# Gated-delta heads of a six-part decoder: query, key and value projections as three float32r products each, with the weights split once for a pair of heads

## The chip, the cores and the metric

One Trainium2 chip, one of its cores. The metric is the device time of one execution in microseconds (us), as the median of several runs. Engines are called PE (TensorE), DVE (VectorE), ACT (ScalarE), POOL (GpSimd) and SP (the engine that issues all DMAs here). PEld is PE's loading of the stationary operand.

## What is computed

A decoder of two blocks on x of 4 x 256 tokens by 256, float32. The change lies in the first part alone, the gated delta rule with 16 key heads and 32 value heads of 128. Reduced to what matters:

```python
qkvz = (x @ W_qkvz).reshape(B, T, HK, 2 * DK + 2 * VR * DV)
q, k, v_pre, z_pre = split(qkvz)
mixed = transpose(concat(q, k, v_pre))
q, k, v = split(silu(causal_conv(mixed, conv_w, taps=4)))
q, k = l2norm(q) * DK ** -0.5, l2norm(k)
M = strict_lower((k * beta) @ k.T * decay)
Tinv = inverse(eye + M)
u, w = Tinv @ (v * beta), Tinv @ (k * beta * exp(g))
...
og = rms_norm(o * silu(z)) * norm_w
x = x + og.reshape(B, T, -1) @ W_out
```

After it come a cross attention, a mixture-of-experts feed-forward, a latent attention, a second cross attention and a quantised feed-forward. None of them is touched.

## The kernel before, in words

The program is a sequence of stages. `constants` loads x, `delta_vectors` (L266) normalises x, makes its transpose xnT, the decays and the gates, and also loads the first head's four weight blocks (`load_front_weights`, L261). `delta_heads` (L369) then runs the 16 heads.

A head h needs a query, a key and two value projections, each 256 channels deep. Because of the reshape in the reference, the query and key blocks of weights serve four heads and the value block serves two; `w_in[0..2]` are the three blocks of 128x2x512, and `w_in[3]` is the block of the gate z. PE makes a projection in two fills (`fill`, L569), each of one PSUM bank: fills 0 and 1 are the key, 2 and 3 the query, 4 to 7 the two values. A fill is two float32 matmuls of 512 columns (L585), which the trace shows as two records each. Their stationary operand is x, taken from `quarters` (x sorted into quarters of the tokens) or from `xqk`, a dense copy of one quarter that DVE makes for each head (`head_numbers`, L883, L886).

The fills go through a ring of two PSUM banks (`front`). ACT takes a full bank out with four copies into `padded` (`unpack`, L743, L751) and with that gives it back. DVE then runs the four taps of the convolution (`conv`, L876 to L880), ACT a SiLU, POOL the squares of key and query (L1103), and PE their sums over channels (F_SS, L593).

The heads are overlapped by hand. In the body of head s, each engine's program reads in the order written:

- PE: products KK and KQ of head s, transposes of v, fills 0 to 5 of the next head, then the end of the previous head (`end`, L613: transposes of the normalised output, L619, and the product with `w_out`, L631), fills 6 and 7, the gate projection z (`fill_z`, L609), then the solve of head s with its many 128x128 products, F_SS of the next head in between.
- DVE: copies for the next head, masks of KK and KQ (L1001, L1005), output scale of the previous head (L975, L978), M (L1016), then convolutions, the 15 steps of a 16x16 inverse (L1035, L1037), more convolutions, the decay exponents (L964, L968) and the outputs.
- POOL: a power for the output norm (L1119), the four products `at` (L1137), the two products `ufac` of the previous head's output (L1126; its tile is printed as d_L2T), which PE's transposes at L619 wait for, then the squares of the next head.
- SP: loads of the decay rows (`load_g_rows`) into `g_row`, the moves of the 16x16 blocks through DRAM, then at L555 and behind it `w_out`, the z block and, every head, the three blocks for the head after next (`load_w`).

Heads 0, 1, 14 and 15 are written out; heads 2 to 13 are a loop of six turns over pairs (`loop`, L492), in which head 2p+1 of one turn is followed by the loop's edge and head 2p+2.

The feed-forward stages behind already use products of split values: `three` (L1174 to L1179) adds high by high, high by low and low by high, as float32r matmuls.

Of the kernel before, what the change touches and what calls it, by code (L numbers as in the profile page):

```python
# [260 lines left out]
def load_front_weights(sp, K, h, sem):  # L261
    for to, source in front_weights(K, h):
        sp.dma_start(to, source).then_inc(sem, 16)


def delta_vectors(nc, K):  # L266
# [4 lines left out]
    with ExitStack() as ctx:  # L271
# [20 lines left out]
        def _(sp):  # L292
# [4 lines left out]
            load_front_weights(sp, K, 0, front_in)  # L297
# [3 lines left out]
            sp.wait_ge(front_in, 64)  # L301
# [67 lines left out]
def delta_heads(nc, K):  # L369
# [34 lines left out]
    with ExitStack() as ctx:  # L404
        t = Tools(nc, ctx, "d_")
        w_in = K["w_in"]
        quarters = t.sb("quarters", [P, KC, 4, B, T // 4])
        xqk = t.sb("xqk", [P, KC, B * T // 4])
# [21 lines left out]
        g_row = t.sb("g_row", [P, NC, VR, B * P])  # L430
        kd = [t.sb(f"kd{a}", [P, B * P]) for a in range(VR)]
        vpp = [t.sb(f"vpp{g}", [P, B * P]) for g in range(NG)]
        E = [t.sb(f"E{g}", [P, B * P]) for g in range(NG)]
        M_all = t.sb("M", [P, NG, B * P])
        M = [M_all[:, g, :] for g in range(NG)]
        squared = [t.sb(f"squared{g}", [P, B * P]) for g in range(NG)]
# [16 lines left out]
        sq = [squared[0:2], squared[2:4]]  # L453
# [11 lines left out]
         u_ready, u_sq, f_part, f_pow, f_ready, uf_ready, dve_sem, taps_in, dve_first, x_ready) = (  # L465
# [5 lines left out]
                "f_ready", "uf_ready", "dve", "taps_in", "dve_first", "x_ready"))  # L471
# [5 lines left out]
        zero_block = TdT_all[:, :, :].rearrange("p g (b t) -> p (g b) t", b=B)[0:SUB, :, SUB:2 * SUB]  # L477
        tokens4 = lambda a, c, b: a[:, b * T + c * P:b * T + (c + 1) * P]
# [29 lines left out]
        def _(sp):  # L508
            def load_w(h):

                for to, source in list(front_weights(K, h))[:3]:
                    sp.dma_start(to, source).then_inc(w_loaded, 16)
# [6 lines left out]
            def load_g_rows(h):  # L519
                one = K["g_rows"][0:1, :]  # L520
                for c in range(NC):
                    rows = bass.AP(tensor=one.tensor, offset=one.offset + h * (VR * NT * P) + c * (B * P),
                                   ap=[[0, P], [NT * P, VR], [1, B * P]])
                    sp.dma_start(g_row[:, c, :, :], rows).then_inc(g_loaded, 16)

            def first():
                sp.dma_start(taps[:, :, :, :], K["conv_w"].rearrange("p (h j k) -> p h j k", j=4, k=TAPS)
                             ).then_inc(taps_in, 16)
                sp.dma_start(normw[:, :], K["norm_w"].rearrange("(p o) -> p o", o=1)).then_inc(taps_in, 16)
                load_g_rows(0)  # L530
                front.wait_full(sp, Step(0, 0), 7)
                load_w(1)

            def body(s, more, prev):
                h = s.pair * 2 + s.parity
                if more:
                    sp.wait_ge(e_raw, s.count(NG, NG))
                    load_g_rows(h + 1)

# [28 lines left out]
        def _(pe):  # L568
            def fill(s, f):  # L569
# [4 lines left out]
                if f == 0:  # L574
                    if not s.is_first():
                        pe.wait_ge(w_loaded, s.count(48, 0))
                    pe.wait_ge(x_ready, s.count(1, 1))
                if f < 8:
                    j = f // 2
                    for k in range(KC):  # L580

                        two = slice((f % 2) * P, (f % 2 + 1) * P)
                        own = xqk[:, k, two] if j < 2 else quarters[:, k, 2 * p + j - 2, :, :].rearrange(
                            "p b t -> p (b t)")[:, two]
                        last = pe.matmul(bank[:, :], own, w_in[min(j, 2)][:, k, :],  # L585
                                         start=(k == 0), stop=(k == KC - 1))
# [82 lines left out]
            def first():  # L669
                pe.wait_ge(setup, 7)  # L670
# [71 lines left out]
        def _(act):  # L742
# [24 lines left out]

            def first():
                act.wait_ge(setup, 7)
# [49 lines left out]
            def body(s, more, prev):  # L819
# [16 lines left out]
                for pair in range(2):  # L836
# [1859 lines left out]
```

## Time and profile before

| | |
|---|---|
| median of 3 runs | 2376.45 us (2374.7 to 2379.55) |
| profiled execution, own time | 2367.67 us |
| its span, first to last instruction | 2366.0 us |
| PE busy | 2136.8 us, 90% |
| DVE, ACT, POOL busy | 1455.2, 1207.1, 557.1 us |
| delta heads, first projection to last output product | 36.5 to 1404.7 us |
| mean granted PE clock | 0.902 of full speed |

The timeline of an engine lists its instructions in order of time, runs of like ones merged; the number in brackets is the time the engine stood idle before, and what ended it. The list of waits adds up who waited for whom. The granted clock is 1.0 at 2.4 GHz and 0.5 at 1.2 GHz. Matmuls are pipelined, so a record's length is more than the distance to the next one; steps are read from one start to the next.

### The profile page before, as it was taken

What the parts mean: (1) busy time and instruction counts of PE and PEld (TensorE: products, weight loads), DVE (VectorE), ACT (ScalarE), POOL (GpSimd) and SP (SyncE); (2) the same over time, 40 slices, a digit from 0 to 9 for tenths busy, and PEclk for the clock granted to TensorE, in tenths of its full rate; (3) what the DMA queues carried; (4) which work ended last, traced back from release to release, by engine and by line L of the source; (5) the groups of instructions that cost most, each with busy time, mean ns of one, the idle gap of its engine ahead of it and who ended that gap; (6) DMA issues with size and microseconds to landing.
All of it is one profiled execution on the core that took longest, in us unless ns stands there. A gap on an engine that the chain in (4) does not pass through costs nothing. (4 is left out here: it accounts for less than half of the span.)

```text
span 2366.0 us, 37382 instructions
## 1 busy us (share of the span) xinstructions
PE 2136.8 (90%) x13108; PEld 1726.4 (73%) x13108; DVE 1455.2 (62%) x2701; ACT 1207.1 (51%) x2713; POOL 557.1 (24%) x330
## 2 busy tenths in 40 slices
PE   4799999999999999999999874999879998699977
PEld 2589779878978977897798763788756665366646
DVE  5756865775686677668767425655456665644443
ACT  4365666566665656656666442333235553333332
POOL 0332322333233233423323211000034432200010
PEclk8799999999999999999999886999989998655569
DMA  3212211211221121122111100211011111520010
GB/s 100 61 28 60 47 28 57 65 29 44 61 48 27 59 65 20 54 60 49 29 55 21 16 12 8 75 47 51 2 31 27 27 27 32 162 52 1 1 40 18
DMA packets 183200, 100.26 MB, mean 42 GB/s; under 512 B 120741, under 2 KB 158631, under 8 KB 183017
## 3 DMA queue, kind: packets, MB, share of 16 engines
q1 hardware_dynamic: 183016, 97.91, 16.0%
q8 instruction: 104, 1.70, 0.3%
q14 instruction: 80, 0.65, 0.1%
HBM read 84.10 MB, written 11.67 MB: 40 GB/s over the span
## 5 line engine op out<-in xcount | busy, mean ns | idle before, releaser
L751 ACT ACTIVATE d_padded<-d_f 64x256 f32<-64x256 f32 x512 | 193.9, 379 | 217.6 <-PE d_f L585 209.8
L784 ACT ACTIVATE d_KX<-d_y 128x512 f32<-128x512 f32 x256 | 152.9, 597 | 141.4 <-PE d_y L647 141.4
L1119 POOL TENSOR_TENSOR d_fb<-d_fb,k_minus_half 128x8 f32<-128x8 f32 x32 | 53.7, 1677 | 488.4 <-DVE d_fb L978 488.4
L2317 DVE TENSOR_REDUCE y_nmax<-y_s 128x4 f32<-128x1024 f32 x64 | 78.3, 1224 | 109.4 <-PE y_s L2128 109.4
L1103 POOL TENSOR_TENSOR d_squared<-d_kT 128x512 f32<-128x512 f32 x32 | 50.5, 1597 | 350.8 <-ACT d_kT L759 350.8
L1137 POOL TENSOR_TENSOR d_at<-d_E,d_KX 128x512 f32<-128x512 f32 x64 | 121.6, 1928 | 4.9 <-DVE d_KX L1005 4.9
L631 PE MATMUL d_w<-d_w_out,d_ogT 128*128 128x256 f32 x512 | 117.6, 389 | 0.6
L609 PE MATMUL d_f<-a_w_z,k_xnT 128*128 128x256 f32 x512 | 116.0, 385 | 1.6 <-ACT d_padded L751 1.5
L585 PE MATMUL d_f<-a_w_v,d_quarters 128*128 128x512 f32 x256 | 116.9, 600 | 0.0
L609 PEld LDWEIGHTS d_f<-a_w_z,k_xnT 128*128 128x128 f32 x512 | 94.8, 190 | 28.9 <-ACT d_padded L751 12.3
L631 PEld LDWEIGHTS d_w<-d_w_out,d_ogT 128*128 128x128 f32 x512 | 98.8, 195 | 16.2 <-issue 2.7
L1056 DVE TENSOR_TENSOR d_nLT<-d_w,d_z 128x512 f32<-128x512 f32 x32 | 22.1, 692 | 125.1 <-PE d_w L640 124.5
L1126 POOL TENSOR_TENSOR d_L2T<-d_nLT,d_fo 128x512 f32<-128x512 f32 x64 | 92.6, 1467 | 5.8 <-DVE d_fo L983 5.8
L878 DVE SCALAR_TENSOR_TENSOR d_vT<-d_padded,d_tap,d_vT 128x1024 f32<-128x1024 f32 x64 | 92.1, 1439 | 2.3
L1078 DVE TENSOR_TENSOR d_nLT<-d_w,d_nL 128x512 f32<-128x512 f32 x32 | 22.0, 687 | 114.9 <-PE d_w L640 114.9
L585 PEld LDWEIGHTS d_f<-a_w_v,d_quarters 128*128 128x128 f32 x256 | 45.7, 189 | 61.7 <-issue 37.3
L803 ACT ACTIVATE d_junk<-d_nLT 128x128 f32<-128x128 f32 x256 | 79.0, 309 | 12.4 <-issue 2.6
L1967 POOL TENSOR_TENSOR l_e<-l_e,l_inv 128x512 f32<-128x512 f32 (+1 forms) x32 | 46.9, 1466 | 143.8 <-DVE l_inv L1931 137.3
L2153 PE MATMUL y_t<-y_qs,y_ks 24*128 24x256 f32 x256 | 77.7, 455 | 1.2 <-ACT y_whole L2253 0.7
L647 PE MATMUL d_y<-d_vpp,d_TdT 128*128 128x128 f32 x512 | 76.9, 313 | 0.7 <-issue 0.7
L640 PE MATMUL d_w<-d_TdT,d_M 128*128 128x128 f32 x512 | 68.8, 278 | 6.8 <-DMA d_TdT<-scr_t 6.8
L2156 PE MATMUL y_t<-y_max_row,y_ones_r 2*128 2x256 f32 x256 | 74.3, 410 | 0.0
(429 smaller groups left out, 5887.5 us busy)
## 6 DMA issues: line engine op xcount, KB each, us to landing
d_g_row<-g_rows SPq DMA_DIRECT2D x32, 512.0 KB, 4.5
a_w_k<-W_qkvz SPq DMA_DIRECT2D x16, 512.0 KB, 4.8
a_w_q<-W_qkvz SPq DMA_DIRECT2D x16, 512.0 KB, 5.6
a_w_v<-W_qkvz SPq DMA_DIRECT2D x16, 512.0 KB, 7.1
a_w_z<-W_qkvz SPq DMA_DIRECT2D x16, 256.0 KB, 3.4
d_w_out<-W_out SPq DMA_DIRECT2D x16, 256.0 KB, 2.8
f_w<-W1T SPq DMA_DIRECT2D x22, 128.0 KB, 2.2
f_w<-W3T SPq DMA_DIRECT2D x22, 128.0 KB, 2.3
```

Of the source, the lines that this page charges most:

```text
L585: last = pe.matmul(bank[:, :], own, w_in[min(j, 2)][:, k, :], start=(k == 0), stop=(k == KC - 1))
L609: last = pe.matmul(front.bank(s, f)[:, i * 256:(i + 1) * 256], xnT[:, k, columns(2 * j + i)], w_in[3][:, k, :], start=(k == 0), stop=(k == ...
L631: last = pe.matmul(work.bank(s, base + YO + j)[:, i * 256:(i + 1) * 256], unit(ogT[2 * c + a], b), w_out[:, a, :], start=(a == 0), stop=(a ...
L647: last = pe.matmul(unit(ybank[a], b), unit(lhsT, b), unit(rhs, b), start=(e % 4 == 0 and b == 0), stop=False, skip_group_check=True)
L751: last = act.activation(padded[j % NCB][64 * half:64 * (half + 1), 2 * (f % 2) + i, TAPS - 1:], front.bank(s, f)[64 * i:64 * (i + 1), half ...
L784: act.activation(out[:, :], ybank[a][:, :], ACT.Copy).then_inc(y_read[a], 1)
L803: last = act.activation(junk[:, :], unit(usil[g], b), ACT.Square, accum_out=ssu[:, g % 2, m:m + 1])
L878: link(dve.scalar_tensor_tensor(out=y, in0=src[:, :, k:k + T], scalar=w[:, j, k:k + 1], in1=y, op0=ALU.mult, op1=ALU.add))
L1126: pool.tensor_tensor(tile4(ufac[g]), tile4(usil[g]), col4(fo[:, g % 2, :], g // 2), ALU.mult).then_inc(uf_ready, 1)
L1137: pool.tensor_tensor(at[g][:, :], E[g][:, :], KQm[c][:, :], ALU.mult).then_inc(at_ready, 1)
L2153: pe.matmul(bank[:, ck * T:(ck + 1) * T], group(ks, j, ROWS)[:, s, b * T + ck * P:b * T + (ck + 1) * P], group(qs, j, ROWS)[:, s, b * T:(b ...
L2317: dve.tensor_reduce(nmax[n % 2][:, 2 * u:2 * u + 2, :].rearrange("p j c -> p (j c)"), score[u][:, :].rearrange("p (i k) -> p i k", k=T), A ...
```

## The change

x and the three weight blocks are split into a high part, rounded to float32r, and a low part, the rest. Each float32 matmul of the fills becomes three float32r matmuls through `three`. The high parts of the weights (`wh`) are made by ACT (`high_weights`), the low parts by DVE in place of the loaded block (`low_weights`), once for a pair of heads; both stand in the body of the even head, for the next pair. The blocks now go from W_qkvz to a scratch tensor `scr_w` in DRAM (`stage_w`) and from there into SBUF (`load_w`), once a pair. For the first pair this happens at the start of `delta_heads`; `delta_vectors` loads the z block alone.

To make room, `g_row` and `squared` go: the decay rows are loaded straight into E, once M and `at` have read the old E, and the squares are written into KX, so POOL waits for `m_ready` and `at_ready` ahead of them. DVE makes two copies `xqk` a head, of the high and the low part.

```diff
@@ delta_vectors, SP
-            load_front_weights(sp, K, 0, front_in)
+            to, source = list(front_weights(K, 0))[3]
+            sp.dma_start(to, source).then_inc(front_in, 16)
...
-            sp.wait_ge(front_in, 64)
+            sp.wait_ge(front_in, 16)
@@ delta_heads, SP
+            def stage_w(s, h):
+                sp.wait_ge(w_loaded, s.pair * 48 + 48)
+                for j, (_, source) in enumerate(list(front_weights(K, h))[:3]):
+                    sp.dma_start(K["scr_w"][j].rearrange("(k p) n -> p k n", p=P), source).then_inc(w_staged, 16)
+            def load_w(count):
+                sp.wait_ge(w_staged, count)
+                for j in range(3):
+                    sp.dma_start(w_in[j][:, :, :], K["scr_w"][j].rearrange("(k p) n -> p k n", p=P)).then_inc(w_loaded, 16)
@@ SP, first
+                for j, (_, source) in enumerate(list(front_weights(K, 0))[:3]):
+                    sp.dma_start(K["scr_w"][j].rearrange("(k p) n -> p k n", p=P), source).then_inc(w_staged, 16)
+                load_w(48)
                 load_g_rows(0)
-                front.wait_full(sp, Step(0, 0), 7)
-                load_w(1)
@@ SP, body
-                if more:
-                    sp.wait_ge(e_raw, s.count(NG, NG))
-                    load_g_rows(h + 1)
+                if s.parity == 0 and not (isinstance(h, int) and h + 2 >= HK):
+                    stage_w(s, h + 2)
...
+                if more:
+                    sp.wait_ge(at_ready, s.count(NG, NG))
+                    load_g_rows(h + 1)
                 sp.wait_ge(sub_done, s.count(1, 1))
...
                 sp.dma_start(w_out[:, :, :], W_out[:, h, :, :]).then_inc(wo_loaded, 16)
+                if s.parity == 0 and not (isinstance(h, int) and h + 2 >= HK):
+                    load_w(s.pair * 48 + 96)
                 if more:
                     load_late(h + 1)
-                    if not (isinstance(h, int) and h + 2 >= HK):
-                        load_w(h + 2)
@@ PE, fill
-                    if not s.is_first():
-                        pe.wait_ge(w_loaded, s.count(48, 0))
+                    pe.wait_ge(w_lo, s.pair * 3 + 3)
...
-                        last = pe.matmul(bank[:, :], own, w_in[min(j, 2)][:, k, :],
-                                         start=(k == 0), stop=(k == KC - 1))
+                        weights = [w[min(j, 2)][:, k, :] for w in (wh, wl)]
+                        last = three(pe, bank[:, :], own, weights, k == 0, k == KC - 1)
@@ ACT
+            def high_weights(pair):
+                act.wait_ge(w_loaded, 48 if pair is None else pair * 48 + 96)
+                for j in range(3):
+                    act.activation(wh[j][:, :, :], w_in[j][:, :, :], ACT.Copy).then_inc(w_hi, 1)
@@ ACT, body, behind the last L2T and ahead of solve(s, 0)
+                if p == 0 and not (isinstance(s.pair, int) and s.pair == END):
+                    high_weights(s.pair)
@@ DVE, head_numbers
-                dve.tensor_copy(xqk[:, :, :], quarters[:, :, h % 4, :, :].rearrange("p k b t -> p k (b t)")
-                                ).then_inc(x_ready, 1)
+                for part, of in zip(xqk, quarters):
+                    last = dve.tensor_copy(part[:, :, :], of[:, :, h % 4, :, :].rearrange("p k b t -> p k (b t)"))
+                last.then_inc(x_ready, 1)
@@ DVE
+            def low_weights(pair):
+                for j in range(3):
+                    dve.wait_ge(w_hi, j + 1 if pair is None else pair * 3 + (4 + j))
+                    dve.tensor_tensor(wl[j], w_in[j][:, :, :], wh[j][:, :, :], ALU.subtract).then_inc(w_lo, 1)
@@ DVE, body, behind output_scaled(s, 0)
+                if p == 0 and not (isinstance(s.pair, int) and s.pair == END):
+                    low_weights(s.pair)
@@ POOL, body
                 if more:
+                    pool.wait_ge(m_ready, s.count(NG, NG))
+                    pool.wait_ge(at_ready, s.count(NG, NG))
                     square(nxt, 0)
```

Three places in the order of the instructions. The first is SP from the front stage to the first head. Before:

```order
L263 DMA a_w_k<-W_qkvz 128x2x512
L263 DMA a_w_q<-W_qkvz 128x2x512
L263 DMA a_w_v<-W_qkvz 128x2x512
L263 DMA a_w_z<-W_qkvz 128x2x256
L299 DMA g_rows<-v_rows 128x2x128
L271 UNCONDITIONAL_BRANCH
L507 UNCONDITIONAL_BRANCH
L527 DMA d_taps<-conv_w 128x256
L529 DMA d_normw<-norm_w 128x1
L524 DMA d_g_row<-g_rows 128x2x512 x2
```

And now:

```order
L293 DMA a_w_z<-W_qkvz 128x2x256
L295 DMA g_rows<-v_rows 128x2x128
L266 UNCONDITIONAL_BRANCH
L507 UNCONDITIONAL_BRANCH
L534 DMA d_taps<-conv_w 128x256
L536 DMA d_normw<-norm_w 128x1
L538 DMA scr_w<-W_qkvz 128x2x512 x3
L519 DMA a_w_k<-scr_w 128x2x512
L519 DMA a_w_q<-scr_w 128x2x512
L519 DMA a_w_v<-scr_w 128x2x512
L531 DMA d_E<-g_rows 128x2x512 x2
```

The key, query and value blocks have moved from the front stage to behind the start of `delta_heads`, and there are two rounds of them, with the decay rows behind both.

The second is DVE at the start of `delta_heads`, between the clearing of its tiles and the first decay exponents. Before:

```order
L936 COPY d_quarters<-k_xnT 128x4x4x64 x2
L940 MEMSET d_inv 128x16
L943 MEMSET d_w 128x1 x4
L886 COPY d_xqk<-d_quarters 128x512
L888 COPY d_tap<-d_taps 128x16
L889 COPY d_sv<-a_vec 128x64
L964 TENSOR_TENSOR d_E<-d_g_row,d_sv 128x512 x4
```

And now, where ACT has made the high quarters before:

```order
L964 TENSOR_TENSOR d_quarters<-k_xnT,d_quarters 128x4x4x64 x2
L953 TENSOR_TENSOR a_w_k<-a_w_k,d_wh 128x1024
L953 TENSOR_TENSOR a_w_q<-a_w_q,d_wh 128x1024
L953 TENSOR_TENSOR a_w_v<-a_w_v,d_wh 128x1024
L970 MEMSET d_inv 128x16
L973 MEMSET d_w 128x1 x4
L907 COPY d_xqk<-d_quarters 128x512 x2
L909 COPY d_tap<-d_taps 128x16
L910 COPY d_sv<-a_vec 128x64
L994 TENSOR_TENSOR d_E<-d_E,d_sv 128x512 x4
```

Three subtractions now stand ahead of the copy that the first fill waits for.

The third is PE in a body, around the end of the previous head. Before:

```order
L585 MATMUL d_f<-a_w_v,d_quarters 128x512 x4
L619 MATMUL d_w<-k_ident,d_L2T 128x128 x16
L631 MATMUL d_w<-d_w_out,d_ogT 128x256 x16
L585 MATMUL d_f<-a_w_v,d_quarters 128x512 x4
L609 MATMUL d_f<-a_w_z,k_xnT 128x256 x16
```

And now, with the last matmul of fill 5 and the first of fill 6 as three products each:

```order
L1211 MATMUL d_f<-d_wh,d_quarters 128x512
L1212 MATMUL d_f<-a_w_v,d_quarters 128x512
L1213 MATMUL d_f<-d_wh,d_quarters 128x512
L627 MATMUL d_w<-k_ident,d_L2T 128x128 x16
L639 MATMUL d_w<-d_w_out,d_ogT 128x256 x16
L1211 MATMUL d_f<-d_wh,d_quarters 128x512
L1212 MATMUL d_f<-a_w_v,d_quarters 128x512
L1213 MATMUL d_f<-d_wh,d_quarters 128x512
```

The order is the same; one matmul has become three, and the transposes and the output product stand where they stood.

## Rows read from the trace of the kernel before

**Rows 1.** Page, part 1: busy us of each engine, share of the span, instructions.
```profile
PE 2136.8 (90%) x13108; PEld 1726.4 (73%) x13108; DVE 1455.2 (62%) x2701; ACT 1207.1 (51%) x2713; POOL 557.1 (24%) x330
```

**Rows 2.** Timeline of PE in head 7: start, length, instruction, [idle before].
```profile
661.00 3.60 PE L585 MATMUL d_f<-a_w_k,d_xqk 128*128 128x512 f32 x8
...
671.68 1.47 PE L619 MATMUL d_w<-k_ident,d_L2T 128*128 128x128 f32 x12
674.29 0.66 PE L619 MATMUL d_w<-k_ident,d_L2T 128*128 128x128 f32 x4 [1.13 <-POOL d_L2T L1126]
674.99 7.14 PE L631 MATMUL d_w<-d_w_out,d_ogT 128*128 128x256 f32 x32
681.97 3.60 PE L585 MATMUL d_f<-a_w_v,d_quarters 128*128 128x512 f32 x8
685.57 7.27 PE L609 MATMUL d_f<-a_w_z,k_xnT 128*128 128x256 f32 x32
```

**Rows 3.** Timeline of POOL in head 7.
```profile
660.81 1.68 POOL L1119 TENSOR_TENSOR d_fb<-d_fb,k_minus_half 128x8 f32<-128x8 f32 x1 [12.50 <-DVE d_fb L978]
662.46 7.81 POOL L1137 TENSOR_TENSOR d_at<-d_E,d_KX 128x512 f32<-128x512 f32 x4
670.24 4.00 POOL L1126 TENSOR_TENSOR d_L2T<-d_nLT,d_fo 128x512 f32<-128x512 f32 x2
```

**Rows 4.** Waits from 150 to 1300 us: total us, times, longest us.
```profile
PE d_w L619 <- POOL d_L2T L1126: 15.6, 14, 1.2
...
PE d_w L685 <- DVE d_KX L1001: 5.0, 9, 0.6
```

**Rows 5.** Timeline of PE in the feed-forward stage, two products of `three`.
```profile
1542.72 0.40 PE L1177 MATMUL f_r<-e_xh,f_wh 128*128 128x512 f32 x1
1542.95 0.39 PE L1178 MATMUL f_r<-e_xl,f_wh 128*128 128x512 f32 x1
```

**Rows 6.** Timeline of ACT in heads 0, 6 and 7.
```profile
53.35 1.55 ACT L751 ACTIVATE d_padded<-d_f 64x256 f32<-64x256 f32 x4 [0.36 <-PE d_f L585]
...
627.70 0.60 ACT L784 ACTIVATE d_KX<-d_y 128x512 f32<-128x512 f32 x1 [2.92 <-PE d_y L647]
...
662.92 1.55 ACT L751 ACTIVATE d_padded<-d_f 64x256 f32<-64x256 f32 x4 [3.00 <-PE d_f L585]
...
683.97 3.19 ACT L751 ACTIVATE d_padded<-d_f 64x256 f32<-64x256 f32 x8 [8.08 <-PE d_f L585]
```

**Rows 7.** Timeline of DVE, end of head 6 and start of head 7.
```profile
653.36 0.69 DVE L1078 TENSOR_TENSOR d_nLT<-d_w,d_nL 128x512 f32<-128x512 f32 x1 [7.17 <-PE d_w L640]
...
657.23 0.42 DVE L886 COPY d_xqk<-d_quarters 128x512 f32 x1
```

**Rows 8.** Timeline of SP at the start of the heads and in head 7.
```profile
32.75 0.94 SPq L524 DMA_DIRECT2D d_g_row<-g_rows  x2
...
685.26 3.77 SPq L551 DMA_DIRECT2D d_TdT<-scr_t  x8
```

**Rows 9.** Timeline of PE in head 0 and at two of the loop's five edges.
```profile
36.51 5.94 PE L585 MATMUL d_f<-a_w_k,d_xqk 128*128 128x512 f32 x8 [7.29 <-DVE d_xqk L886]
...
573.68 3.60 PE L640 MATMUL d_w<-d_kT 128*128 128x128 f32 x16 [2.23 <-issue]
...
905.98 2.05 PE L640 MATMUL d_w<-d_kT 128*128 128x128 f32 x16 [2.18 <-issue]
```

**Rows 10.** One stretch: busy us (instructions) per engine, granted clock, DMA share, GB/s.
```profile
573.60:577.00 3.40, 3.32 (x15) 3.32 (x16) 1.72 (x5) 2.90 (x15) 0.00 (x0) 0.51 0.05 10
```

**Rows 11.** DMA issues, KB each, us to landing: up to 90 us, then whole span.
```profile
a_w_v<-W_qkvz SPq DMA_DIRECT2D x2, 512.0 KB, 5.7
...
scr_s<-y_khl SPq DMA_DIRECT2D x3, 512.0 KB, 16.7
```

**Rows 12.** Groups by shape: count, busy us, mean ns, idle before.
```profile
L759 ACT ACTIVATE d_vT<-d_vT 128x1024 f32<-128x1024 f32 x32 | 33.6, 1048 | 2.7 <-DVE d_vT L880 2.7
```

**Rows 13.** One line's durations in ns: min, median, max, first and last start.
```profile
L1602 DVE TENSOR_TENSOR f_wl<-f_w,f_wh x22: 945/947/948, 1481.2 to 1666.9; 128x768 fp32r<-128x768 f32 x22
```

More of the change, by code:

```diff
@@ L406, in delta_heads @@
         w_in = K["w_in"]
-        quarters = t.sb("quarters", [P, KC, 4, B, T // 4])
-        xqk = t.sb("xqk", [P, KC, B * T // 4])
+        quarters = [t.sb(f"quarters{i}", [P, KC, 4, B, T // 4], F32R) for i in range(2)]
+        xqk = [t.sb(f"xqk{i}", [P, KC, B * T // 4], F32R) for i in range(2)]
+        wh = [t.sb(f"wh{j}", [P, KC, width], F32R) for j, width in enumerate((2 * T, 2 * T, 2 * T))]
+        wl = [w[:, :, :].bitcast(F32R) for w in w_in[0:3]]
         w_out = t.sb("w_out", [P, VR, DIM])
@@ L429, in delta_heads @@
         fo = t.sb("fo", [P, VR, NT])
-        g_row = t.sb("g_row", [P, NC, VR, B * P])
         kd = [t.sb(f"kd{a}", [P, B * P]) for a in range(VR)]
         vpp = [t.sb(f"vpp{g}", [P, B * P]) for g in range(NG)]
-        E = [t.sb(f"E{g}", [P, B * P]) for g in range(NG)]
+        E_all = t.sb("E", [P, NG, B * P])
+        E = [E_all[:, g, :] for g in range(NG)]
         M_all = t.sb("M", [P, NG, B * P])
         M = [M_all[:, g, :] for g in range(NG)]
-        squared = [t.sb(f"squared{g}", [P, B * P]) for g in range(NG)]
         KX = [t.sb(f"KX{j}", [P, B * P]) for j in range(4)]
@@ L452, in delta_heads @@
         first_order = ogT[0:VR]
-        sq = [squared[0:2], squared[2:4]]
+        sq = [KX[0:2], KX[2:4]]
         to_sub = K["scr_d"]
@@ L582, in fill @@
                         two = slice((f % 2) * P, (f % 2 + 1) * P)
-                        own = xqk[:, k, two] if j < 2 else quarters[:, k, 2 * p + j - 2, :, :].rearrange(
-                            "p b t -> p (b t)")[:, two]
-                        last = pe.matmul(bank[:, :], own, w_in[min(j, 2)][:, k, :],
-                                         start=(k == 0), stop=(k == KC - 1))
+                        own = [x[:, k, two] for x in xqk] if j < 2 else [
+                            x[:, k, 2 * p + j - 2, :, :].rearrange("p b t -> p (b t)")[:, two] for x in quarters]
+                        weights = [w[min(j, 2)][:, k, :] for w in (wh, wl)]
+                        last = three(pe, bank[:, :], own, weights, k == 0, k == KC - 1)
                 elif f == F_SS:
@@ L766, in gate @@
                                              ACT.Silu), s, f)
+            def high_weights(pair):
+                act.wait_ge(w_loaded, 48 if pair is None else pair * 48 + 96)
+                for j in range(3):
+                    act.activation(wh[j][:, :, :], w_in[j][:, :, :], ACT.Copy).then_inc(w_hi, 1)
             def first():
-                act.wait_ge(setup, 7)
+                for k in range(KC):
+                    act.activation(quarters[0][:, k, :, :, :].rearrange("p q b t -> p b q t"), of_quarters(k), ACT.Copy
+                                   ).then_inc(x_split, 1)
+                high_weights(None)
+                act.wait_ge(setup, 6)
                 s = Step(0, 0)
```

31 lines of the change are left out of this document (16 added, 15 removed).

## The prediction

> **What bounds the kernel now.** The page comes first: PE is busy for 90% of the span [rows 1], and the fills that the change rewrites are PE work, so fewer PE microseconds look like time won. The question is which wait ends last where the fills stand. For that I read the timeline of one head in the middle. In head 7 fills 0 to 5 run from 661.00 to 671.68, and what follows does not start freely: PE does twelve transposes of the previous head's output, then stands for 1.13 us until POOL has made the last factor, and goes on at 674.29 [rows 2]. POOL's chain to there is a power, four products and two products, from 660.81 to 674.24 without a break [rows 3]; it begins when DVE has masked KQ and scaled the output, so the fills do not feed it. The list of waits says that this is the rule: 14 such waits, 15.6 us, 1.1 us each [rows 4]. From 674.29 on PE sets the pace: output product, fills 6 and 7, gate projection, solve, each on the heels of the other [rows 2].
>
> So a head has two halves. Up to the transposes it is the chain from KK over DVE and POOL that ends last, and from there on it is PE.
>
> **The price of a fill.** Before: six fills in 10.68 us [rows 2], 1.78 each. Three float32r products of 512 columns start 0.23 us apart in the feed-forward stage, where they are the same instructions from the same helper [rows 5]; a fill has two channel blocks, six products, 1.37 us. But a fill is also taken out by ACT, in 1.55 us [rows 6]. ACT started on fill 0 at 662.92, 1.92 us after PE did, so some 0.2 us lie between PE's last start and ACT [rows 2, 6]. With two banks each bank's turn is 1.37 + 0.2 + 1.55 + some 0.1 back to PE = 3.2 us for two fills, 1.6 a fill: ACT takes over as the bound of the ring, and six fills end about 1.35 us earlier, not 2.5.
>
> **Fills 0 to 5: nothing.** Those 1.35 us run into POOL, whose chain stays where it is. PE's wait at the transposes grows from 1.1 to about 2.5 us. If POOL's chain did come forward too, they would be worth 14 x 1.35 = 18.9 us; that is a rival below.
>
> **Fills 6 and 7: a gain of 5.5 us.** They start at 681.97 with both banks free, and the gate projection, which needs the first bank back, starts 3.60 us later, at 685.57 [rows 2]. After: 1.37 for fill 6, 0.24 to ACT, 1.55 to take it out, 0.05 back = 3.21 us. That is 0.39 us a head, in the heads 1 to 14: 5.5 us. It shows only if nothing else ends last behind the gate projection. The next wait there is the inverse coming back from DRAM; the last of its loads is issued by 689.03 [rows 8], 3.7 us before PE comes to it behind the gate projection, and PE does not stand there; I take it that 0.4 us of this can go. Head 0 has no previous head to end and waits for that inverse in any case; head 15 has no fills.
>
> **The second copy of x: a loss of 3.8 us.** DVE makes two copies where it made one, 0.42 us [rows 7]. In nine heads PE's transposes of v waited for DVE's masks (5.0 us in all) [rows 4], and in these DVE's lateness goes straight into POOL's chain: 9 x 0.42 = 3.8. In the five heads behind the loop's edge DVE is early and it costs nothing. The lower bound is 0; the upper, should the copies to float32r take the 0.9 us of a 768-wide subtraction each [rows 13], 9 x 1.4 = 13 us. I stay at the row of the same copy.
>
> **The splitting of weights: a loss of 1 us.** ACT makes three copies of 1024 elements, 1.05 us each [rows 12], 3.15 in all, in a gap of 2.92 us before the solve [rows 6]. That leaves 0.2 us at most in the seven even heads that do it, 1.4 us at the outside, 0 if they follow one another more closely; I take 1. DVE's three subtractions, 0.947 us for 768 elements [rows 13] and so about 1.2 each, fall into the 7.17 us in which it waits for PE [rows 7]; nothing. If they were twice as long they would just fit.
>
> **Loads: nothing in a body.** The staging is issued at the start of an even body and the load half a body later, both behind the moves of the inverse. The decay rows now come ahead of the inverse's store, in a stretch in which SP waits for DVE. POOL's new waits are for its own products and for DVE's M, both done long before.
>
> **The start: a loss of 14.6 us.** The first head's weights used to be loaded under the front stage; PE's first fill began at 36.51 [rows 9]. Now they come after it, in a chain. The first staging issue takes the place of the decay rows at 32.75; three issues take 1 us [rows 8]. No transfer from DRAM to DRAM is in this trace. From below it cannot beat a load of the same size, the third of which landed 5.7 us after its issue: done at 39.4. From above I take the stores to a scratch tensor, 16.7 us [rows 11]: 50.4. The store was one of six in a queue, the load one of three, as here; I stay near it, at 40.7. The load after it takes 1 + 5.7: 47.4. ACT's first copy is done at 48.5, and DVE's three subtractions follow at 1.2 each: 52.1. Two copies of x: 52.9, 16.4 us later than now. Of this the eight fills of head 0 win back about 1.8: from PE's first start to the end of the last unpack they took 54.90 - 36.51 = 18.4 us [rows 6, 9], and now a slow first fill of some 2.7, 0.2 to ACT and eight turns of ACT at 1.6 to 1.8 make 16.6. Net 14.6, with 12 and 24 as ends.
>
> **The clock: a loss of 6.2 us.** Behind the 1.1 us waits the clock stays up in every head. The nearest rows to a wait of 2.5 us are the loop's five edges, where PE stands for 2.2 us. Behind two of them the granted clock was 0.51, the 1.2 GHz level [rows 10], and the 16 records of KK took 3.60 us; behind the other three 2.05 (one of each in [rows 9]). So a fall costs 1.55 us. Two in five of 14 heads would be 5.6; the new wait is cut in two by four transposes, so I take four: 6.2 us. The ends are 0 and 14 x 1.55 = 21.7. The Trainium skill (TensorE: Matmul & The Clock Gate, HAM oscillation — how this bites in real kernels) tells of a kernel in which the waits between bursts of matmuls sent every burst back to the lower clock; by that rule the sum would take the 21.7. The trace here agrees in two edges of five.
>
> **Sum.** 14.6 + 3.8 + 1.0 + 6.2 - 5.5 = 20.1 us more. The profiled execution took 2367.67 us of its own, 8.8 less than the median of the runs; it becomes 2387.8. On the median's footing, 2376.45 + 20.1 = 2396.5 us, which is what I predict: slower by 0.8%.
>
> **The rivals.**
>
> - The clock holds behind the longer waits. For it: three edges of five. Then 13.9 more, 2390.3 us. Chance 0.2.
> - The clock falls in every head, as the skill's rule has it. 35.6 more, 2412.0 us. Chance 0.1; the edges speak against every time.
> - POOL's chain comes forward with the fills and the change is faster. POOL's four products take 7.81 us [rows 3], though nothing in them depends on PE; if they are held up by DVE's work beside them, another spacing of DVE could release them. From the point where POOL ends 1.35 us earlier, fills 0 to 5 pay 18.9 us and there is no long wait for the clock: 14.6 + 3.8 + 1.0 - 5.5 - 18.9 = 5.0 less, 2371.4 us. Against it: DVE stands in the same order ahead of POOL, only 0.42 later. Chance 0.06.
> - The first staging takes as long as the scratch store: 10 us more than forecast, 2406 us. Chance 0.06.
> - The change does not do what it says, and three products cost PE what the float32 matmul cost: excluded by the 0.23 us of [rows 5].
>
> **How the numbers follow.** The forecast has the other 0.58; its own range, by the bounds of the copies and the start, is 2388 to 2405. For eight in ten I add the rival in which the clock holds, with a start at its lower end, and part of the way to the clock falling everywhere: 2384 to 2410. What this kernel's runs can tell from no change is about 0.2%, 4.8 us. Faster by more takes the POOL rival: 0.06. Within 0.2% takes the clock holding, a start at its lower end and fewer low stretches elsewhere: 0.08. Slower: 0.86.
>
> **What the profile after would show.** Right: PE's first fill near 53 us; fills 1.6 us apart with PE waiting for ACT's unpack; waits of 2 to 3 us in all at the transposes of the output, in two pieces; the gate projection 3.2 us after fill 6; some heads with the output product at the lower clock. Wrong: a first fill before 48 us; transposes that follow the fills at once; or heads shorter by more than 0.5 us.

## The result, and the profile after

| | before | after |
|---|---|---|
| median | 2376.72 us (2374.7 to 2379.55, 4 runs) | 2394.26 us (2391.38 to 2399.55, 4 runs) |
| profiled execution, own time | 2367.67 us | 2399.55 us |
| its span | 2366.0 us | 2397.7 us |
| mean granted PE clock | 0.902 | 0.899 |

The change made the kernel slower: ratio 1.0075, 95% interval [1.0053, 1.0098]. The forecast was 2396.5 us. The two profiled executions lie 31.9 us apart, the medians 17.5: the one of before is 9 us under its median, the one of after 5 us over its own. So a term read from the two traces can be right in its place, while the sum of such terms comes out above the medians.

The page's first part, to be held against [rows 1]:

```profile
PE 2122.5 (89%) x13364; PEld 1788.5 (75%) x13364; DVE 1499.2 (63%) x2741; ACT 1234.9 (52%) x2739; POOL 571.7 (24%) x330
```

PE is 14.3 us less busy than before and the kernel is longer: less work on PE did not make it shorter. First the start, from the timeline of all engines after the change (start, length, instruction, idle time before):

```profile
35.62 2.02 SPq L538 DMA_DIRECT2D scr_w<-W_qkvz  x3
42.92 0.39 SPq L519 DMA_DIRECT2D a_w_k<-scr_w  x1
...
49.27 1.06 ACT L780 ACTIVATE d_wh<-a_w_k 128x1024 fp32r<-128x1024 f32 x1 [12.49 <-DMA a_w_v<-scr_w]
50.44 1.22 DVE L953 TENSOR_TENSOR a_w_k<-a_w_k,d_wh 128x1024 fp32r<-128x1024 f32 x1 [10.82 <-ACT d_wh L780]
...
52.71 1.22 DVE L953 TENSOR_TENSOR a_w_v<-a_w_v,d_wh 128x1024 fp32r<-128x1024 f32 x1
54.06 0.76 DVE L907 CAST d_xqk<-d_quarters 128x512 fp32r<-128x512 f32 x2
54.97 0.77 PE L1211 MATMUL d_f<-d_wh,d_xqk 128*128 128x512 f32 x1 [22.88 <-DVE d_xqk L907]
```

Each step waits for the one above. PE's first fill comes at 54.97, against 36.51 in [rows 9]: 18.5 us later. Of these, 2.9 us are no part of the change, since the front stage already ran that much later in this execution: its 32 products with W_ba took 7.09 us here and 3.82 in the profiled execution of before. Both lengths occur with either kernel: 7.09 in the kernel before with POOL's order changed, 3.84 in the change with its copies made early, two of the experiments below.

Head 7 of after, PE's timeline, to be held against [rows 2]:

```profile
679.58 2.36 PE L693 MATMUL d_w<-k_ident,d_vT 128*128 128x128 f32 x16 [0.91 <-DVE d_KX L1031]
681.70 0.47 PE L1211 MATMUL d_f<-d_wh,d_xqk 128*128 128x512 f32 x1
...
691.35 1.04 PE L627 MATMUL d_w<-k_ident,d_L2T 128*128 128x128 f32 x8
693.21 0.65 PE L627 MATMUL d_w<-k_ident,d_L2T 128*128 128x128 f32 x4 [0.82 <-POOL d_L2T L1158]
695.11 0.66 PE L627 MATMUL d_w<-k_ident,d_L2T 128*128 128x128 f32 x4 [1.25 <-POOL d_L2T L1158]
695.61 7.07 PE L639 MATMUL d_w<-d_w_out,d_ogT 128*128 128x256 f32 x32
702.33 0.58 PE L1211 MATMUL d_f<-d_wh,d_quarters 128*128 128x512 f32 x1
...
705.79 7.21 PE L617 MATMUL d_f<-a_w_z,k_xnT 128*128 128x256 f32 x32 [0.34 <-ACT d_padded L759]
```

Fills 0 to 5 now take 691.35 - 681.70 = 9.65 us (10.68 before), and the output product still starts 13.91 us after fill 0 (13.99 before). The microsecond that the fills save stands in the two waits for POOL, 0.82 and 1.25. From the product to the gate projection it is 10.18 us, before 10.58. The list of waits from 150 to 1310 us (total, times, longest) shows the same over all heads:

```profile
PE d_w L648 <- issue: 13.2, 8, 2.6
...
PE d_w L627 <- POOL d_L2T L1158: 27.9, 28, 1.3
...
PE d_w L693 <- DVE d_KX L1031: 8.0, 9, 0.9
```

The wait for POOL was 15.6 us and that for DVE's masks 5.0 [rows 4].

Last, the clock. Two more stretches of PE's timeline after the change:

```profile
723.80 3.73 PE L601 MATMUL d_f<-k_ones,d_KX 128*128 128x1 f32 x32
727.39 3.11 PE L655 MATMUL d_y<-d_vpp,d_TdT 128*128 128x128 f32 x16
730.29 2.54 PE L648 MATMUL d_w<-d_KX,d_L2T 128*128 128x128 f32 x16
...
778.59 0.66 PE L627 MATMUL d_w<-k_ident,d_L2T 128*128 128x128 f32 x4 [1.32 <-POOL d_L2T L1158]
779.08 8.76 PE L639 MATMUL d_w<-d_w_out,d_ogT 128*128 128x256 f32 x32
```

and the rows of two windows (length, busy us of PE, PEld, DVE, ACT and POOL, granted clock, DMA share, GB/s):

```profile
728.50:732.00 3.50, 3.50 (x20) 3.50 (x19) 3.50 (x7) 1.21 (x3) 2.22 (x1) 0.57 0.00 0
779.20:782.60 3.40, 3.40 (x10) 2.74 (x9) 2.81 (x15) 0.69 (x1) 0.00 (x0) 0.52 0.49 104
```

The same output product takes 7.07 us in head 7 and 8.76 here, at a granted clock of 0.52, the 1.2 GHz level. The groups behind F_SS (L601), 1.85 us each at full clock, take up to 3. That was so before the change too, in the same head:

```profile
703.54 3.97 PE L593 MATMUL d_f<-k_ones,d_squared 128*128 128x1 f32 x32
707.37 3.76 PE L647 MATMUL d_y<-d_vpp,d_TdT 128*128 128x128 f32 x16
710.92 3.18 PE L640 MATMUL d_w<-d_KX,d_L2T 128*128 128x128 f32 x16
```

```profile
707.40:710.80 3.40, 3.40 (x17) 3.40 (x18) 3.15 (x6) 0.60 (x1) 2.90 (x1) 0.50 0.00 0
```

From KK of head 1 to KK of head 15 the granted clock is down in 21 stretches after the change, 75.1 us in all: 14 behind F_SS, one in each head, 5 at the output product (in the heads behind the loop's edge), 2 at the edge itself. Before there were 12, 47.8 us: 10 behind F_SS and 2 at the edge, none at the product. A few stretches are twice as long as the rest; counted as two falls each, there are 22 falls after the change (15 of them behind F_SS) and 14 before (12 behind F_SS). From here on falls are counted so.

Where the time between the two profiled executions went:

| place | before | after | later by |
|---|---|---|---|
| first fill | 36.51 | 54.97 | 18.5 |
| KK of head 1 | 158.13 | 174.38 | 16.3 |
| KK of head 15 | 1313.44 | 1341.16 | 27.7 |
| span | 2366.0 | 2397.7 | 31.7 |

KK of a head is the first product of its body. So head 0 wins back 2.2 us, heads 1 to 14 lose 11.5, and some 4 us come behind, nearly all of it in stages that the change does not touch and not explained here.

### The profile page after: what moved, and what is told of

It reads as the page before. It is cut to its first block and busy times, and to the rows that moved or that the text cites. A ratio compares the mean times of both kernels' runs of the same rounds, so it can differ in the third digit from the quotient of the medians.

```text
span 2397.7 us, 37989 instructions
## 1 busy us (share of the span) xinstructions
PE 2122.5 (89%) x13364; PEld 1788.5 (75%) x13364; DVE 1499.2 (63%) x2741; ACT 1234.9 (52%) x2739; POOL 571.7 (24%) x330
## 5 line engine op out<-in xcount | busy, mean ns | idle before, releaser
L1135 POOL TENSOR_TENSOR d_KX<-d_kT 128x512 f32<-128x512 f32 x32 | 49.8, 1577 | 369.5 <-ACT d_kT L767 369.5
L639 PE MATMUL d_w<-d_w_out,d_ogT 128*128 128x256 f32 x512 | 124.5, 406 | 0.0
L639 PEld LDWEIGHTS d_w<-d_w_out,d_ogT 128*128 128x128 f32 x512 | 104.7, 207 | 15.7
L1158 POOL TENSOR_TENSOR d_L2T<-d_nLT,d_fo 128x512 f32<-128x512 f32 x64 | 106.2, 1678 | 5.8 <-DVE d_fo L1013 5.8
L1211 PE MATMUL d_f<-d_wh,d_xqk 128*128 128x512 f32 x128 | 55.8, 436 | 27.4 <-DVE d_xqk L907 22.9
L627 PE MATMUL d_w<-k_ident,d_L2T 128*128 128x128 f32 x256 | 41.3, 300 | 42.5 <-POOL d_L2T L1158 36.6
L655 PEld LDWEIGHTS d_y<-d_vpp,d_TdT 128*128 128x128 f32 x512 | 74.9, 232 | 0.9 <-issue 0.9
L601 PE MATMUL d_f<-k_ones,d_KX 128*128 128x1 f32 x512 | 62.7, 257 | 13.6 <-POOL d_KX L1135 13.4
```

Of the source, the lines that this page charges most:

```text
L639: last = pe.matmul(work.bank(s, base + YO + j)[:, i * 256:(i + 1) * 256], unit(ogT[2 * c + a], b), w_out[:, a, :], start=(a == 0), stop=(a ...
L655: last = pe.matmul(unit(ybank[a], b), unit(lhsT, b), unit(rhs, b), start=(e % 4 == 0 and b == 0), stop=False, skip_group_check=True)
L1158: pool.tensor_tensor(tile4(ufac[g]), tile4(usil[g]), col4(fo[:, g % 2, :], g // 2), ALU.mult).then_inc(uf_ready, 1)
```

## The experiments

All ratios are to the kernel before, measured on the same chip in the same series. A difference to the change compares with its 2394.26 us, which come from another series; the medians of the kernel before lie between 2373.68 and 2376.72 us in these series and the interval of the change is 11 us wide, so such a difference is good to some 5 us. Line numbers shift by a few from kernel to kernel; the tile names stay.

### The start alone: the first weights come under the front stage again

```diff
@@ delta_vectors, SP
+            for j, (_, source) in enumerate(list(front_weights(K, 0))[:3]):
+                sp.dma_start(K["scr_w"][j].rearrange("(k p) n -> p k n", p=P), source).then_inc(staged, 16)
...
+            sp.wait_ge(staged, 48)
+            for j in range(3):
+                sp.dma_start(K["w_in"][j][:, :, :], K["scr_w"][j].rearrange("(k p) n -> p k n", p=P)).then_inc(front_in, 16)
@@ delta_heads, SP, first
-                for j, (_, source) in enumerate(list(front_weights(K, 0))[:3]):
-                    sp.dma_start(K["scr_w"][j].rearrange("(k p) n -> p k n", p=P), source).then_inc(w_staged, 16)
-                load_w(48)
```

> The changed kernel with one thing undone: the first pair's weights are staged and loaded in the front stage, as the unsplit ones were before; the splitting stays where it is. Theory (most of the loss is the chain of transfers at the start of the heads): the first fill waits only for ACT's and DVE's splitting, some 7.5 us behind the start of the heads in place of 20, so about 12.5 us less than the changed kernel, near 2382 us. Rival (the loss is spread over the heads, by splitting and slower clock): within 3 us of the changed kernel, 2391 to 2397 us.

Measured: 2380.37 us, ratio 1.0025 [1.0013, 1.0036], 13.9 us less than the change. ACT's copies and DVE's subtractions remain ahead of PE; PE's first fill in its timeline:

```profile
44.36 0.76 PE L1215 MATMUL d_f<-d_wh,d_xqk 128*128 128x512 f32 x1 [12.10 <-DVE d_xqk L911]
```

10.6 us earlier than after the change, still 7.9 later than before, some 3 of them the front stage's own. The start is the largest term of the loss, and 10.6 us of it are the two rounds of DMA; the rest of the 13.9 lies within the 5 us above.

### The second copy of x alone: both copies made a body earlier

```diff
@@ DVE, body, behind output_scaled(s, 0)
+                if more and not (isinstance(h, int) and h + 2 >= HK):
+                    dense(h + 2)
@@ DVE, the two copies out of head_numbers into a function of their own
-            def head_numbers(s, h, link):
...
+            def dense(h):
                 for part, of in zip(xqk, quarters):
                     last = dve.tensor_copy(part[:, :, :], of[:, :, h % 4, :, :].rearrange("p k b t -> p k (b t)"))
                 last.then_inc(x_ready, 1)
...
+            def head_numbers(s, h, link):
```

> The changed kernel with both copies of x moved from the start of a body, where DVE is late in nine heads, to the end of the body before, where DVE waits for PE. Theory (DVE's start sets POOL's chain in these heads): 0.75 us less in nine heads, about 6.8 us less than the changed kernel, near 2387.5 us, and in the odd heads the masks of KK start 0.7 us sooner after DVE's outputs. Rival (DVE's copies are hidden): no difference over 2 us.

Measured: 2389.98 us, 1.006 [1.0042, 1.0077], 4.3 us less than the change, which is not clear of the 5 us above; the forecast was 6.8. PE's wait for DVE's masks fell from 8.0 to 1.7 us, which is as expected; there were 25 falls of the clock instead of 22, and that took part of it back. On the two traces heads 1 to 14 are 2.6 us shorter.

### POOL out of the way, in the change and in the kernel before

The same edit in both kernels: POOL makes the last factors ahead of its four `at`.

```diff
@@ POOL, body
+                if prev:
+                    output_factor(prev, 1)
                 for g in range(NG):
...
-                if prev:
-                    output_factor(prev, 1)
```

> The changed kernel with POOL's order changed: the two output factors of the previous head ahead of the four products at. Theory (the gain of fills 0 to 5 runs into POOL's chain): PE's waits at the output's transposes, 2.07 us in the odd heads and 1.9 in those behind the loop's edge, go, and the five falls of the clock behind them too: 27 to 36 us less than the changed kernel, 2358 to 2367 us. If DVE's inverse or its way through DRAM is next, up to 8 us of that stay. Rival (POOL is not what PE waits for): within 3 us of the changed kernel.

> The kernel before with the same change of POOL's order and nothing else. Theory: only the wait of 1.1 us in 14 heads goes, 15 us less than before, near 2361 us; so the three products are worth about 19 us more in this order than in the old one, and the changed kernel in this order ends below or beside this one in spite of its start. Rival (the fills' gain was lost elsewhere): this kernel stays 15 to 20 us below the changed one in the same order, as before stays below the change.

Measured: in the change 2379.95 us, 1.0021 [1.0006, 1.0036], 14.3 less. In the kernel before 2378.81 us, 1.0014 [1.0002, 1.0026]: nothing gained, and if anything some 4 us lost. Both expectations were missed. PE at the output product, before with this edit:

```profile
675.76 1.91 PE L619 MATMUL d_w<-k_ident,d_L2T 128*128 128x128 f32 x16
679.06 7.15 PE L631 MATMUL d_w<-d_w_out,d_ogT 128*128 128x256 f32 x32 [1.38 <-ACT d_ogT L816]
```

and the change with it:

```profile
683.45 0.89 PE L639 MATMUL d_w<-d_w_out,d_ogT 128*128 128x256 f32 x3 [1.39 <-ACT d_ogT L834]
```

The wait for POOL is gone and one of 1.4 us for ACT, which takes the transposes out, stands in its place. Before, POOL's 1.13 us covered it exactly, so its removal bought nothing. In the change the product now starts some 12.9 us after fill 0 instead of 13.91: the microsecond of the fills, 14 times, makes 14.5 us on the trace, against 14.3 between the medians. It was there all along, hidden behind POOL. What the expectations counted on besides, the end of the falls of the clock, came only in part: none is left at the product, but behind F_SS there are 18 falls instead of 15, and in the kernel before 19 instead of 12.

### The waits for POOL filled with idle transposes

PE transposes the identity 6 and 10 times within the two waits; what it makes there is read by nobody.

```diff
@@ PE, end
+                    if g >= 2:
+                        for i in range((0, 0, 6, 10)[g]):
+                            pe.transpose(unit(work.bank(s, base + OT + g), i % B), K["ident"][:, :], K["ident"][:, :])
                     pe.wait_ge(uf_ready, prev.count(NG, g + 1))
```

> The changed kernel with 6 and 10 extra transposes of the identity on PE in the two pieces of its wait for POOL at the output's transposes; they write the bank that the true transposes overwrite, and the output is the same. Theory (the longer wait costs nothing itself beyond POOL's time, but lets the clock fall behind it in the five heads after the loop's edge): no fall of the clock in the output product any more, some 5 x 1.55 = 8 us less than the changed kernel, 2385 to 2389 us. Rival (the falls there come from elsewhere, or move to another place): the same number of low stretches and within 3 us of the changed kernel.

Measured: 2409.83 us, 1.0144 [1.0127, 1.0162], 15.6 us more than the change: a miss with the other sign. The waits were filled, and the product ran at full clock in every head. This is the pair behind the loop's edge that took 8.76 us above:

```profile
787.49 0.66 PE L630 MATMUL d_w<-k_ident,d_L2T 128*128 128x128 f32 x4 [0.23 <-POOL d_L2T L1161]
787.98 7.07 PE L642 MATMUL d_w<-d_w_out,d_ogT 128*128 128x256 f32 x32
```

The time was lost elsewhere. At the loop's edge PE stopped twice (waits for `issue` 23.4 us in 10 pieces, against 13.2 in 8):

```profile
765.06 0.82 PE L651 MATMUL d_w<-d_kT 128*128 128x128 f32 x5 [2.55 <-issue]
767.99 2.71 PE L651 MATMUL d_w<-d_kT 128*128 128x128 f32 x11 [2.11 <-issue]
```

In the change the second stop was shorter at the same edge:

```profile
762.20 1.60 PE L648 MATMUL d_w<-d_qT,d_kT 128*128 128x128 f32 x12 [0.41 <-issue]
```

And there were 24 falls of the clock instead of 22: five fewer at the product, three more behind F_SS, four more at the edge. The 10.2 us of stops and 2 x 1.55 = 3.1 make 13.3; on the two traces heads 1 to 14 are 14.1 us longer, and the medians lie 15.6 apart. So the falls at the product can be bought off, but not with these extra PE instructions in the loop. Nor is the wait enough by itself: it stands in all 14 heads of the change, and the product fell in five; why in these is open. That the longer instruction stream causes the second stop fits, and was not shown by itself.

### F_SS in two halves

The key's eight one-column products go between the first and the second pair of the solve's preparation; the query's eight stay.

```diff
@@ PE, body
                 for pair in range(2):
                     gs = (2 * pair, 2 * pair + 1)
+                    if pair == 1 and more:
+                        sums(nxt, 0)
...
                 if more:
                     fill(nxt, F_SS)
@@ PE, fill
-                    pe.wait_ge(sq_done, s.count(4, 4))
-                    for j in range(2):
...
+                    last = sums(s, 1, sums(s, 0) if s.is_first() else None)
```

> The changed kernel with the 16 one-column products of F_SS split: those for the key before the second pair's LT and L, those for the query where all stood. Theory (the clock falls behind F_SS in each of 14 heads, at 1.5 us each): the low stretches there go, 15 to 22 us less than the changed kernel, 2372 to 2380 us. Rival (the low stretches cost little, as the engine waits elsewhere in any case): no more than 5 us less.

> The kernel before with the sixteen one-column products alone split into two eights, nothing else. Theory (a clock fall behind them costs 1.55 us, and the kernel before had ten): 15 us less than before, about 2361 (2358 to 2364). Rivals: the falls come back at other places, 2368 or more; or, as between the two versions of before with the factor first (2378.81 and 2353.51), 25 us less, about 2351.

Measured: in the change 2378.06 us, 1.0013 [1.0003, 1.0022], 16.2 less. In the kernel before 2348.28 us, 0.9886 [0.987, 0.9903], 27 us less: the largest gain of the study from one edit. The change with F_SS in halves, on PE's timeline and in the window that had the clock at 0.57:

```profile
721.48 1.84 PE L587 MATMUL d_f<-k_ones,d_KX 128*128 128x1 f32 x16
723.19 2.03 PE L663 MATMUL d_y<-d_vpp,d_TdT 128*128 128x128 f32 x16
```

```profile
728.50:732.00 3.50, 3.50 (x33) 3.50 (x32) 0.10 (x1) 2.20 (x5) 0.00 (x0) 1.00 0.02 5
```

And the kernel before with it, to be held against the rows of the kernel before above:

```profile
695.15 1.84 PE L578 MATMUL d_f<-k_ones,d_squared 128*128 128x1 f32 x16
696.86 2.03 PE L655 MATMUL d_y<-d_vpp,d_TdT 128*128 128x128 f32 x16
698.73 2.01 PE L648 MATMUL d_w<-d_KX,d_L2T 128*128 128x128 f32 x16
```

```profile
699.00:702.40 3.40, 3.40 (x32) 3.40 (x31) 3.27 (x6) 2.32 (x4) 1.19 (x1) 1.00 0.25 87
```

No fall is left behind F_SS in either. In all there are 10 falls (34.1 us) where there were 22 (75.1 us), five at the product and five at the edge; in the kernel before 4 (13.7 us), all at the edge, where there were 14 (47.8 us). Less came of it in the change because a wait appears that had not been there:

```profile
PE d_w L656 <- ACT d_KX L812: 8.3, 6, 1.4
```

It follows ACT's three copies of the weights, in the six even heads of the loop. These stand on ACT beside F_SS, and half of F_SS, 1.7 us, has now moved away from there. The slow clock was not what had hidden them: one head of the change with POOL out of the way, head 2, has the whole F_SS, all three copies and no fall, and PE goes on without a wait for ACT (its granted clock was 1.00 from 300 to 315 us):

```profile
301.41 3.63 PE L601 MATMUL d_f<-k_ones,d_KX 128*128 128x1 f32 x32
304.91 2.03 PE L655 MATMUL d_y<-d_vpp,d_TdT 128*128 128x128 f32 x16
306.77 2.01 PE L648 MATMUL d_w<-d_KX,d_L2T 128*128 128x128 f32 x16
```

In the kernel before, the trace bears out the price of a fall: from KK of head 1 to KK of head 15 it took 1139.9 us instead of 1155.3, 15.4 less, and ten falls fewer at 1.55 are 15.5. The two profiled executions as a whole lie 16.1 us apart. The medians lie 27 apart, which the expectation (15) missed; the other 11 us are no difference between these traces, since the profiled execution of the kernel before lies 7 us under this median and that of the edit 3 us above its own. What the other executions of the kernel before lose is open.

### Everything at once

The four edits (start, copies, factor, F_SS) in the change, and the last two in the kernel before:

> The changed kernel with the four edits together: weights in the front stage, early copies, factor first, split sums. Theory (the parts are separate places and add): 13 + 4 to 7 + 14 + 15 to 20 less than the changed kernel, 2340 to 2350 us. Rival (they release the same wait): not under 2360 us.

> The kernel before with factor first and split sums, so the float32 fills in the same surroundings as the run with the four edits. Theory: the low stretches behind F_SS go here too, 15 to 20 us less than before, 2355 to 2362 us; the three products with their start mended are then 10 to 15 us below this, by 1 us a head in fills 0 to 5 and 0.4 in 6 and 7. Rival (the float32 fills cost no more than the products): the run with the four edits within 4 us of this one.

Measured: 2354.17 us, 0.9907 [0.989, 0.9923], and 2353.51 us, 0.9905 [0.989, 0.992]. The change is 40 us faster for it and no better than the kernel before with two of the edits. The first expectation was missed by 4 us: the parts did not quite add. Of the second the rival came in. From the output product of head 0 to that of head 15 it is 1205.5 us in the one and 1204.3 in the other. On the trace the fills win 1.0 to 1.1 us a head ahead of the product and 0.3 behind it; ACT's copies take 1.4 back in every second head:

```profile
623.64 2.05 PE L659 MATMUL d_w<-d_KX,d_L2T 128*128 128x128 f32 x16 [1.38 <-ACT d_KX L816]
```

and in most of the other heads a residual fall behind the first half of F_SS stands where the kernel before has one at the loop's edge, with a little more waiting at that edge.

### The weight split spread out

On top of the four edits, ACT's three copies one by one, in places where it stood idle:

```diff
@@ ACT, body
-                    high_weights(s.pair)
+                    high_weights(s.pair, (0,))
                 act.wait_ge(m_ready, s.count(NG, NG))
...
                     silu(nxt, 3)
+                if split:
+                    high_weights(s.pair, (1,))
...
                 squares(s, 1)
+                if split:
+                    high_weights(s.pair, (2,))
```

> The version with all four edits (2354.17 us), with ACT's three copies of the weights to float32r no longer in a row ahead of the solve: one stays, one goes behind the last SiLU, one behind the first squares. Theory (the split of the weights is the 1.38 us that PE waits for ACT's KX in six heads there): that wait goes, a third copy costs about 0.3, so 6 x 1.1 = 6.5 us less: about 2347.5 (2345 to 2350). Rival (the wait moves to S or KX behind it): 2352 to 2356.

Measured: 2345.33 us, 0.9874 [0.9858, 0.9891], 8.8 us less. The wait went from 8.3 to

```profile
PE d_w L659 <- ACT d_KX L816: 1.0, 6, 0.2
```

This is the lowest median of the study, 30 us under the kernel before of its series and 49 us under the change. In the same series the kernel before with F_SS in halves took 2348.28 us; the two intervals overlap over two thirds of their length, so five edits on top of the rewritten fills have hardly passed one edit without them.

### Fills 6 and 7 into the wait for POOL

```diff
@@ PE, end
                 for g in range(NG):
+                    if g == 2:
+                        for f in ahead:
+                            fill(s.next(), f)
                     pe.wait_ge(uf_ready, prev.count(NG, g + 1))
```

> The changed kernel with fills 6 and 7 moved on PE between the second and the third group of output transposes, into the wait for POOL; other engines untouched. PE comes to the gate projection some 2.8 us earlier in a head. Theory (behind PE stands the inverse that comes back from DRAM: in head 7 of the changed kernel its last load was issued near 709.7, each lands 2.1 us later, so about 711.8 to 712.2, and PE came to it at 712.84): only 0.6 us a head can be had, 14 x 0.6 = 8 us, and up to 8 us for the five clock falls at the output product; 2378 to 2386 us, and PE waits for d_TdT at the start of the solve, about 2 us in most heads. Rival (PE's own work ends last there): 14 x 2.8 = 39 us, 2347 to 2355 us, no wait for d_TdT.

Measured: 2373.85 us, 0.9994 [0.9981, 1.0008], 20.4 less than the change. PE now comes early to the solve and stands there:

```profile
667.16 0.48 PE L1214 MATMUL d_f<-d_wh,d_xqk 128*128 128x512 f32 x1
...
697.29 1.16 PE L651 MATMUL d_w<-d_TdT,d_M 128*128 128x128 f32 x8 [2.02 <-DMA d_TdT<-scr_t]
```

```profile
PE d_w L651 <- DMA d_TdT<-scr_t: 26.0, 14, 2.1
```

From fill 0 to the solve it is 30.1 us; after the change it was 712.84 - 681.70 = 31.1, before 692.67 - 661.00 = 31.7. So only 1.0 us a head, 14 us in all, could be had beyond the change in this way; the rest is the falls at the product, which are gone (22 falls became 17). The theory stood, a little too low: behind PE the inverse that returns from DRAM ends last. In this half of a head PE, POOL, ACT and this transfer end within some 1.5 us of one another.

## Why the prediction was right, point by point

**Fills 0 to 5, nothing: right.** Their 1.03 us (forecast 1.35) went into the wait for POOL, whose chain did not come forward. The rival that had it come forward fell. Fills came 1.61 us apart, as forecast. Moving POOL's work released the microsecond: 14.3 us.

**Fills 6 and 7, 0.39 us a head: right in sum, by luck in its parts.** From the product to the gate projection it is 0.40 less. But from fill 6 to the gate projection it takes 705.79 - 702.33 = 3.46 us, where 3.21 was forecast; that is 0.14 less than before. The other 0.26 lie ahead of fill 6, which starts 6.72 us behind the product instead of 6.98; the prediction had no such term, and no run explains it. That 0.4 us could still go behind them held; the experiment with the fills ahead puts the end of that room at 1.0 us.

**The second copy of x, 3.8 us: right in its place.** The wait in nine heads grew by 0.33 each, 3.0 us; that moving the copies away bought 4.3 is not clear of noise.

**The splitting of weights, 1 us: mis-sized, but within its bounds.** It cost nothing in the change, and its bound of 0.2 us a head held even at full clock. It held only as long as the whole of F_SS stood beside the copies: with half of F_SS moved away they cost 1.38 in each of six heads, 8.3 us. DVE's subtractions of the second and third block took 2.06 us each in the heads, not 1.2; as forecast, no wait of PE comes of them, nor of the loads.

**The start, 14.6 us: right.** First fill 15.6 us later, without the front stage's own 2.9 (forecast 16.4), of which head 0 won back 2.2 (forecast 1.8). From the first staging issue to the load's took 7.3 us (forecast 8), so the rival of a slow staging fell. Taking the DMAs out brought the first fill 10.6 us forward.

**The clock, 6.2 us: the step that failed.** It said: "a fall costs 1.55 us", and took four heads, at the new wait alone. At the wait it was nearly that, five; but three more came behind F_SS (15 against 12), a place that the prediction did not look at although the kernel before already had twelve of its fourteen falls there. Eight falls at 1.55 are 12.4 us, twice the forecast. The rivals "holds" and "falls in every head" both fell.

**The sum.** Heads 1 to 14: 12.4 for the clock, 3.0 for DVE, 2.0 at the loop's edge (`issue` 13.2 us against 11.2), less 0.40 x 14 = 5.6, make 11.8; measured 11.5. With 15.6 - 2.2 = 13.4 for the start the trace shows about 25 us where the forecast had 20.1, and the medians 17.5. So the forecast stood closer to the medians than its terms do to the trace; that is luck in the profiled execution it started from.

The Trainium skill (TensorE: Matmul & The Clock Gate, HAM oscillation — how this bites in real kernels), which the prediction drew on, blames waits between bursts. Here 15 of 22 falls came behind F_SS, where PE's records leave no gap at all; so a list of waits alone does not find them.

## What to carry to other kernels

Before pricing fewer PE microseconds, find for each stage what ends next behind PE and by how much; here three engines and a transfer ended within 1.5 us, so each removal showed the next wait and not the gain. Look in the trace for stretches of low granted clock before looking for waits: moving eight one-column products was worth more than the whole rewrite of the fills. And an operation that costs nothing may be covered by work of another engine that the next edit moves away.

## What was not expected of the hardware

Thirty-two records of one-column products in a row, 3.73 us, were followed by a granted clock of 0.57 and work of 1.85 us that took up to 3, in all 14 heads of the change and in ten of the kernel before; why four heads escaped there is open. Sixteen at a time, 1.84 us, with other products between, were not in the two runs with that edit alone; with all four edits seven falls came behind the first sixteen. Whether it is the single column or the place in the solve, no run separates. From the last group ahead of F_SS (d_nLT, d_nL) to the third group behind it took 732.67 - 721.85 = 10.8 us after the change, and 9.0 us with F_SS in halves, counting both (726.90 - 719.62 and the 1.7 of the half that moved). Of these 1.8 us, 0.2 are that the two halves are shorter than the whole, so a fall there costs some 1.6 us, as the 1.55 of [rows 9].

At the loop's edge PE stops for 2.2 us with nothing to wait for in the profile; with sixteen more transposes in each head's part of the loop a second stop grew from 0.41 to 2.11 us. The Trainium skill (Runtime: NRT & Kernel Launch, Instruction fetch mechanics) says that a taken branch breaks the sequential prefetch of instructions and, where its target is not fetched yet, makes an engine wait for the fetch. The place agrees with this trace, and no run here separates that cause from others.
